# A graph layer on one core: rounds of eight superchunks in pairs, and one two-tensor comparison for five one-hots

### What does this kernel compute?

```python
h = jnp.maximum(_layernorm(x, axis=-1), 0.0)
# _L0_gnn_ref(h, edge_attr_64, edge_weight1, src, dst, W_node, W_review):
h = feat @ W_node.T
rf = review_feat @ W_review.T
m = (h[src_idx] + rf) * edge_w
rst = jax.ops.segment_sum(m, dst_idx, num_segments=N_NODES)
# result
x = x + rst
```

### Which lines change?

A round is now eight superchunks, at positions 3 and 7 gathered and the others picked: twelve rounds and a last part of five, of which two are gathered. There are 75 picked and 26 gathered superchunks instead of 88 and 13. Scatter, hits and weighing take two superchunks in one go; a bank of sums holds two pairs, a pair spreads over 80 + 31 nodes, and there are two `acc` banks. The five `tensor_scalar` comparisons (one scalar per partition) of a picked superchunk become one `tensor_tensor` of 5120 elements against a stored f16 table with runs of 128. The one-hot ring grows from four to six. Gathered superchunks in a pair with a picked one carry four cleared blocks beside their rows.

```diff
-KINDS = [MATMUL, MATMUL, MATMUL, MATMUL, ROWS, MATMUL, MATMUL, MATMUL, MATMUL]
-LAST_KINDS = [ROWS, ROWS] + KINDS[2:]
-SETS = 3
-RING = 4
-ROW_BUFFERS = 2
+KINDS = [MATMUL, MATMUL, MATMUL, ROWS, MATMUL, MATMUL, MATMUL, ROWS]
+LAST_KINDS = [MATMUL, MATMUL, MATMUL, ROWS, ROWS]
+PAIRS = len(KINDS) // 2
+SETS = 2
+PER = PAIRS // SETS
+RUN = 128
...
-        lo_id = sb("lo_id", [P, PARTS], F32)
+        lo_id = sb("lo_id", [P, PARTS, RUN], F16)
...
-        one_hot = sb("one_hot", [P, RING, PARTS, SC], F16)
+        one_hot = sb("one_hot", [P, len(mm_slots), PARTS, SC], F16)
...
-        acc = pb("acc", [P, BANK])
+        acc = [pb(f"acc{u}", [P, BANK]) for u in range(SETS)]
...
             def make_one_hot(i, q):
                 dve.wait_ge(lo_loaded[q], (i + 1) * 32)
-                then, there = earlier(i, q, RING)
-                wait(dve, picked_ready[there], then * HALVES + HALVES)
-                for k in range(PARTS):
-                    last = nc.vector.tensor_scalar(one_hot[:, q % RING, k, :], lo_bc[:, q, :], lo_id[:, k:k + 1],
-                                                   None, ALU.is_equal)
-                last.then_inc(onehot_ready[q], 1)
-            def find_hits(i, j):
-                here = bass.ds(i * len(KINDS) + j, 1)
-                nc.vector.tensor_tensor(hit[:, j, :, :], window[:, :, :],
-                                        near_t[:, here, :].to_broadcast([P, NEAR, TILES]),
-                                        ALU.is_equal).then_inc(hit_ready[j], 1)
-            def weigh(i, j):
-                here = bass.ds(i * len(KINDS) + j, 1)
-                wait(dve, scattered[j], i)
-                dve.wait_ge(hit_ready[j], i + 1)
-                nc.vector.tensor_tensor(S[:, j, :, :].rearrange("p t j -> p j t"), hit[:, j, :, :],
-                                        w_t[:, here, :].to_broadcast([P, NEAR, TILES]),
-                                        ALU.mult).then_inc(S_ready[j], 1)
+                wait(dve, picked_ready[q], i * HALVES)
+                runs = [P, PARTS, SC // RUN, RUN]
+                nc.vector.tensor_tensor(one_hot[:, q, :, :].rearrange("p k (r e) -> p k r e", e=RUN),
+                                        lo_bc[:, q, :].rearrange("p (r e) -> p r e", e=RUN).unsqueeze(1).to_broadcast(runs),
+                                        lo_id[:, :, :].unsqueeze(2).to_broadcast(runs),
+                                        ALU.is_equal).then_inc(onehot_ready[q], 1)
+            def both(table, i, p, n):
+                return table[:, bass.ds(i * len(KINDS) + 2 * p, n), :].rearrange("p s t -> p (s t)").unsqueeze(1).to_broadcast(
+                    [P, NEAR, n * TILES])
+            def find_hits(i, p, n):
+                nc.vector.tensor_tensor(hit[:, p, :, 0:n * TILES], window[:, :, 0:n * TILES], both(near_t, i, p, n),
+                                        ALU.is_equal).then_inc(hit_ready[p], 1)
+            def weigh(i, p, n):
+                wait(dve, scattered[p], i)
+                dve.wait_ge(hit_ready[p], i + 1)
+                nc.vector.tensor_tensor(S[:, p, 0:n * TILES, :].rearrange("p t j -> p j t"), hit[:, p, :, 0:n * TILES],
+                                        both(w_t, i, p, n), ALU.mult).then_inc(S_ready[p], 1)
...
             def make(i, kinds):
                 first_round = isinstance(i, int) and i == 0
-                second_or_later = not first_round
                 for j, kind in enumerate(kinds):
+                    p, n = j // 2, min(2, len(kinds) - j)
                     if first_round and j == 0:
+                        make_one_hot(i, 0)
                         dve.wait_ge(near_table_ready, HALVES)
                         dve.wait_ge(repeats_cleared, 1)
                         dve.wait_ge(place_ready, 1)
-                    find_hits(i, j)
-                    if kind == MATMUL:
+                    if j % 2 == 0:
+                        find_hits(i, p, n)
+                    if kind == MATMUL and not (first_round and j == 0):
                         make_one_hot(i, kinds[:j].count(MATMUL))
-                    weigh(i, j)
-                    if j == 0 and second_or_later:
+                    if j % 2 == 0:
+                        weigh(i, p, n)
+                    if j == 1 and not first_round:
+                        add_acc(i - 1, 0, (i - 2, 1))
+                    if j == 2 and not first_round:
                         gather_set(i - 1, 1)
-                    if j == 2 and second_or_later:
+                    if j == 5 and not first_round:
                         add_acc(i - 1, 1, (i - 1, 0))
-                    if j == 3 and second_or_later:
-                        gather_set(i - 1, 2)
-                    if j == 5 and second_or_later:
-                        add_acc(i - 1, 2, (i - 1, 1))
                     if j == 6:
                         gather_set(i, 0)
-                    if j == 8:
-                        add_acc(i, 0, None if first_round else (i - 1, 2))
...
-            def scatter(i, j, kinds=KINDS):
-                u, q, r = j // PER, kinds[:j].count(MATMUL), kinds[:j].count(ROWS)
-                at = (j % PER) * WIDE
-                width = WIDE if kinds[j] == MATMUL else G
-                if j % PER == 0:
+            def scatter(i, p, kinds=KINDS):
+                u, n = p // PER, min(2, len(kinds) - 2 * p)
+                at = (p % PER) * WIDE
+                width = WIDE if MATMUL in kinds[2 * p:2 * p + n] else G
+                if p % PER == 0:
                     wait(pe, local_ready[u], i)
...
-                for pair in range(GRP // 2):
-                    for c in range(HALVES):
-                        for g in range(2):
-                            t, lane = c * GRP + 2 * pair + g, (2 * c + g) * NEAR
-                            last = nc.tensor.matmul(near_bank[u][lane:lane + NEAR, at:at + width], S[:, j, t, :],
-                                                    V[:, j, t, 0:width], start=(pair == 0), stop=(pair == GRP // 2 - 1),
...
+                for g in range(GRP):
+                    for s in range(n):
+                        for c in range(HALVES):
+                            t, lane = c * GRP + g, (HALVES * s + c) * NEAR
+                            last = nc.tensor.matmul(near_bank[u][lane:lane + NEAR, at:at + width], S[:, p, s * TILES + t, :],
+                                                    V[:, 2 * p + s, t, 0:width], start=(g == 0), stop=(g == GRP - 1),
                                                     skip_group_check=True)
-                last.then_inc(scattered[j], 1)
...
             def products(i, kinds):
                 first_round = isinstance(i, int) and i == 0
-                done = 0
                 for j, kind in enumerate(kinds):
                     if kind == MATMUL:
                         pick(i, kinds[:j].count(MATMUL))
-                        if j == 0 and not first_round:
-                            scatter(i - 1, len(KINDS) - 1)
-                        for ready in range(done, j):
-                            scatter(i, ready)
-                        done = j
                     if j == 0 and not first_round:
+                        scatter(i - 1, PAIRS - 1)
+                    if j > 0 and j % 2 == 0 and kind == MATMUL:
+                        scatter(i, j // 2 - 1)
+                    if j == 2 and not first_round:
                         sum_set(i - 1, 1)
-                    if j == 3 and not first_round:
-                        sum_set(i - 1, 2)
                     if j == 6:
                         sum_set(i, 0)
```

More of the change, by code:

```diff
@@ L17 @@
 NEAR = 32
-FAR = 80
+SLACK = 80
 BLK = 5
@@ L44, in gnn_kernel @@
     STEP = SC * N // E
-    LEAD = (FAR - STEP) // 2
-    SPAN = (PER - 1) * STEP + FAR
+    LEAD = (SLACK - STEP) // 2
+    FAR = SLACK + STEP
+    NP = -(-NS // 2)
     FULL = NS // len(KINDS)
-    REST = LAST_KINDS[:NS - FULL * len(KINDS)]
-    assert REST == [ROWS, ROWS] and SETS == PER == 3 and ROW_BUFFERS >= len(REST)
-    COLS = max((NS - 1) * STEP + FAR, LEAD + N)
+    REST = LAST_KINDS
+    assert FULL * len(KINDS) + len(REST) == NS and NS % 2 == 1
+    COLS = max((NP - 1) * 2 * STEP + FAR, LEAD + N)
     NODES_P = BLK * PARTS
@@ L55, in gnn_kernel @@
     BLOCKS = -(-N // BANK)
-    assert (FULL * len(KINDS) - PER) * STEP - LEAD >= RUNS[-1][0] * NODES_P
+    assert (FULL - 1) * len(KINDS) * STEP - LEAD >= RUNS[-1][0] * NODES_P
     assert LO_ROWS * NODES_P == N and LO_ROWS + 1 <= P and BLK == PARTS
-    assert SETS * SPAN + H <= BANK and PER * WIDE <= BANK
+    assert PER * WIDE <= BANK and (PER - 1) * 2 * STEP + FAR <= BANK - H
     def by_node(a):
@@ L67, in gnn_kernel @@
     row_slots = [j for j, kind in enumerate(KINDS) if kind == ROWS]
-    assert len(mm_slots) % RING == 0 and len(mm_slots) % (BANKS // HALVES) == 0
+    assert len(mm_slots) % (BANKS // HALVES) == 0 and KINDS[1::2].count(ROWS) == len(row_slots)
     with ExitStack() as ctx:
@@ L94, in gnn_kernel @@
```

(134 more changed lines are left out.)

73 lines of the change are left out of this document (30 added, 43 removed).

### Where does the old version spend its time?

The page is one execution under the profiler, slowest core; times in us unless marked ns, Lnnn a source line. Parts: engine busy times, 40 slices in busy tenths (PEclk is TensorE's granted clock), DMA queues, the critical chain, the costliest instruction groups (busy, mean ns, idle before and its releaser), DMA issues.

```text
span 466.6 us, 21468 instructions
## 1 busy us (share of the span) xinstructions
PE 388.2 (83%) x9066; PEld 358.5 (77%) x9066; DVE 294.3 (63%) x823; ACT 90.8 (19%) x192; POOL 167.8 (36%) x119
## 2 busy tenths in 40 slices
PE   2699998599859949967995995898699499879986
PEld 1599998489759949967994994797599389769975
DVE  4588979546906955691693686369169546916811
ACT  5522221112202202211220221122022012202200
POOL 5071170700650281084048018206502800645820
PEclk9989999879959988996997998799599879979985
DMA  4676676725534453462564456246244625633000
GB/s 137 161 172 176 175 181 174 163 53 147 133 72 123 132 142 78 133 152 54 138 143 107 111 136 148 50 138 155 65 127 130 140 53 146 149 65 68 7 6 21
DMA packets 124899, 54.37 MB, mean 117 GB/s; under 512 B 111089, under 2 KB 113128, under 8 KB 124796
## 3 DMA queue, kind: packets, MB, share of 16 engines
q1 hardware_dynamic: 121314, 51.68, 40.9%
q0 software_dynamic: 3328, 0.86, 4.3%
q10 hardware_dynamic: 154, 0.20, 0.1%
HBM read 51.84 MB, written 0.81 MB: 113 GB/s over the span
## 4 chain that ended last, share of the span: by engine, by line
PE 64%; issue 16%; SPq 9%; POOL 5%; DMA 4%; DVE 1%; POOLq 0%
PE picked L697 24%; PE picked L698 24%; PE near L719 10%; POOL V L370 5%; SPq L225 5%; PE acc L733 4%; PE near L768 3%; SPq L275 2%; DMA V<-h_dram,src_now 2%; DMA dst_row<-in_dst_dram 1%; DMA src_now<-src_t 1%; SPq L278 1%; DVE lo_b L473 0%; SPq L219 0%; SPq L265 0%
## 5 line engine op out<-in xcount | busy, mean ns | idle before, releaser
L697 PE MATMUL picked<-h_hi,one_hot 128*128 128x80 f16 x3520 | 289.1, 210 | 46.9 <-issue 42.3
L697 PEld LDWEIGHTS picked<-h_hi,one_hot 128*128 128x128 f16 x3520 | 277.8, 105 | 58.7 <-issue 57.4
L698 PE MATMUL picked<-h_lo,one_hot 128*128 128x80 f16 x3520 | 289.0, 210 | 14.6 <-issue 14.6
L698 PEld LDWEIGHTS picked<-h_lo,one_hot 128*128 128x128 f16 x3520 | 277.8, 105 | 16.2 <-issue 16.2
L370 POOL DMA_INDIRECT V<-h_dram,src_now x104 | 161.8, 1555 | 278.2 <-DMA src_now<-src_t 233.1
L512 DVE TENSOR_SCALAR one_hot<-lo_bc,lo_id 128x1024 f16<-128x1024 f16 x440 | 181.7, 476 | 2.6 <-DMA lo_bc<-lo_b_dram 2.5
L436 ACT ACTIVATE V<-picked 128x320 f32<-128x320 f32 x176 | 76.9, 437 | 349.1 <-PE picked L698 347.4
L560 DVE TENSOR_TENSOR agg<-agg,acc 80x142 f32 (+2 forms) x34 | 10.0, 295 | 147.8 <-PE acc L733 147.8
L719 PE MATMUL near<-V,S 128*32 128x144 f32 (+1 forms) x1616 | 68.1, 292 | 3.3 <-DMA V<-h_dram,src_now 3.3
L526 DVE TENSOR_TENSOR S<-hit,w_t 128x256 f32<-128x256 f16 x101 | 59.9, 595 | 2.1 <-DVE hit L518 2.1
L719 PEld LDWEIGHTS near<-V,S 128*32 128x32 f32 x1616 | 41.3, 112 | 10.5 <-issue 2.2
(11 more groups left out here) (69 smaller groups left out, 52.4 us busy)
## 6 DMA issues: line engine op xcount, KB each, us to landing
V<-in_edge_attr_dram SPq DMA_DIRECT2D x202, 128.0 KB, 3.3
lo_bc<-lo_b_dram SPq DMA_DIRECT2D x88, 250.0 KB
V<-h_dram,src_now POOLq DMA_INDIRECT x104
lo_bc<-lo_b_dram SPq DMA_DIRECT2D x88, 6.0 KB
src_row<-in_src_dram SPq DMA_DIRECT2D x1, 400.0 KB
dst_row<-in_dst_dram SPq DMA_DIRECT2D x1, 400.0 KB
w_row<-in_edge_weight_dram SPq DMA_DIRECT2D x1, 400.0 KB
lo_b_dram<-lo_b SPq DMA_DIRECT2D x1, 384.0 KB
```

What stands on the lines that cost most here:

```text
L697: nc.tensor.matmul(picked(q, c)[:, g, :], edges, h_hi[:, k, :], start=(k == 0), stop=False)
L698: last = nc.tensor.matmul(picked(q, c)[:, g, :], edges, h_lo[:, k, :], start=False, stop=(k == PARTS - 1))
```

### How fast was the old version?

| | |
|---|---|
| time, median of 3 runs | 469.9 us (465.26 to 471.12) |
| the profiled execution | 468.61 us, span 466.6 us |
| granted TensorE clock, mean | 0.888 |
| TensorE matmul busy | 388.2 us (83%) x9066 |
| VectorE busy | 294.3 us (63%) x823 |
| ScalarE busy | 90.8 us (19%) x192 |
| GpSimd busy | 167.8 us (36%) x119 |
| mean share of the DMA engines in use, 130 to 418 us | 0.44 to 0.48 |

### Faster or slower?

New time over old: 1.0701, so slower.

The kernel after takes 502.74 us (497.16 to 503.23, four runs), the kernel before 469.79 us (465.26 to 471.12, four runs). The ratio is 1.0701, interval 1.061 to 1.0792: slower by 7%, although TensorE got 12.6% fewer matmul records (7926 instead of 9066). The ratios here are taken over fast runs alone (a run more than 1.5% above the fastest of its kernel is left out), and are not exactly the quotient of the medians beside them.

A forecast was written before the change was run, and what follows sets the result against it. TensorE was taken to bound the kernel: eleven looped rounds of about 32.2 us cost 354 us, and with all else (66 us before, about -7 and +11 us) about 424 us, 427 us measured; range 413 to 448.

The forecast's parts named there:

- a fixed 15 us of GpSimd: GpSimd's gathers: 8 x 1555 ns plus gaps per gathered superchunk, 30 us a round, hidden if below 32.
- 32 us of TensorE: TensorE's round of eight after the change: 23.2 us of matmul records plus 9 us kept, about 32.2 us.
- VectorE's own price: VectorE: 2.8 us per 5120-element comparison at two f16 elements a cycle; about 26 us a round in all, still hidden.
- the rival of half that rate: VectorE: comparison at one element a cycle, 5.5 us; 42 us a round, about 530 us; slower in all given 0.05.
- The milder rival: GpSimd or VectorE only becomes co-critical: rounds of 34 us, about 447 us; no chance of its own given.
- the 424 us of the sum: Whole span: eleven looped rounds at 354 us plus all else, about 424 us, or 427 us as measured time.
- the start and the end: Outside the looped rounds: 66 us before; first round about -7 us, last part about +11 us.
- TensorE's price: TensorE per round of eight: 616 records at 37.7 ns, 23.2 us, plus 9 us kept, about 32.2 us.
- The count of records: TensorE round of eight: 6 x 80 + 8 x 16 + 8 = 616 matmul records, 23.2 us.
- The 9 us a round of pause and low clock: TensorE: of the old round's 9.8 us of starting pause and lower granted clock, 9 us kept for the new round.

### Why was the prediction wrong?

The forecast was 427 us (413 to 448) and faster with a chance of 0.90; it measured 502.74 us, 7% slower.

**Main cause, and the step that failed.** The prediction took the eight gather instructions of a superchunk as a fixed 15 us of GpSimd (8 x 1555 ns and gaps), 30 us a round, and hid them under 32 us of TensorE; VectorE's comparison it priced by its own length alone and called it hidden. But the two engines are tied: a gather instruction that starts while VectorE runs a comparison with two tensor inputs makes next to no headway until that is over. 66 of the 208 gathers started inside one, and none of them took less than 2.28 us; unhindered ones took 0.94. The mean was 1875 ns, so two gathered superchunks were 16 x (1.875 + 0.30) = 34.8 us of a round of 36.4 us, the scatters waited 124.3 us for rows, and GpSimd set the time: start 24.3 us, 208 x 2.175 = 452 us, 6 us of longer pauses, and a tail of 12 us. The proof that it is this one instruction: with only the five one-tensor comparisons put back, the kernel took 401.98 us and the gather 1343 ns. With the two-tensor comparison alone in the kernel before, it took 485.32 us against 469.49 us, and the gather went from 1555 to 2276 ns.

**Kind, not length.** One tensor_scalar comparison of the same 5120 outputs took VectorE 2873 ns, a little longer than the 2816 ns of the tensor_tensor one, and left the gather at 1115 ns and the kernel at 349.31 us. (It compares with the first id only.) Cutting the two-tensor comparison into five raised VectorE's time to 3410 ns a superchunk and brought 26 us back, 477.13 us, with gathers at 1780 ns: shorter instructions help a little. With four fifths of the two-tensor comparison left out it was one run of 355.3 us and 1162 ns.

The Trainium skill, SBUF — State Buffer, section "Who interferes with whom", has the rule: a VectorE instruction with two inputs in SBUF contends with a GpSimd instruction that reads SBUF. The traces agree, and the gather does read its indices from SBUF: 1875 ns on the mean beside such comparisons, 1115 ns beside the one-tensor comparison of the same length. The same section infers that tensor_tensor does not stall descriptor generation. Here the instruction of an indirect DMA was held all the same; whether that was in reading its indices or in writing its descriptors, no run tells. That it is the second SBUF input and not another trait of the instruction was not tried on its own either (a table in PSUM would be the test).

**The old mean already held the effect.** An unhindered gather took 0.94 us in every trace; the 1555 ns of the kernel before was an average over hindered and free ones, with one gathered superchunk a round. Its own timeline (GpSimd, below) showed a 5.63 us gather beside 0.94 us ones, and I read past it. A mean of that sort can't be carried over to another mix of neighbours.

```profile
164.11 0.94 POOL L370 DMA_INDIRECT V<-h_dram,src_now  x1 [0.30 <-issue]
165.36 5.63 POOL L370 DMA_INDIRECT V<-h_dram,src_now  x1 [0.31 <-issue]
```

**VectorE's own price was right.** 2.8 us was forecast for the comparison and 2816 ns measured, 1.8 elements a ns; the rival of half that rate (5.5 us, 530 us in all) did not come. The time came out on its side by another way. The milder rival, GpSimd or VectorE co-critical at 34 us a round and 447 us, named the right engine among its two and was too small: 36.4 us a round. That is 46 of the 71 us by which the span of 495.4 us passed the 424 us of the sum. The other 25 us are the start and the end, 95 us in place of 70: the sum took them as TensorE left them, though gathers pace those too. GpSimd starts its first at 24.3 us and then never pauses for long.

**TensorE's price was too high.** The count of records (616 a round) and 37.7 ns each were right: with the one long one-tensor comparison 1060 records took 40.00 us at full clock, 37.7 ns. The 9 us a round of pause and low clock that I kept did not belong to the new round. That kernel ran a round in 24.0 us (first gathers at 74.9 and 291.0 us, nine rounds between), against 32.2 forecast. So the rest of the change is worth more than forecast (427 of 469.9 us would be 0.91): with the five scalar comparisons the kernel took 0.8506 of the time before (0.8423 to 0.8589), and even there gathers at 1343 ns made the scatters wait 50.0 us for rows. How much of that is the shorter TensorE work, the pairs or the lost pause was not taken apart.

### What carries over to other kernels?

Before exchanging one VectorE instruction for another of equal length, look at what GpSimd does beside it: a comparison with two tensor inputs made the indirect gathers beside it 1.4 to 1.7 times as long on the mean here (2276 against 1555 ns, 1875 against 1343 and 1115 ns), one with a scalar per partition did so much less. When a mean duration is far above the shortest records of the same instruction, lay the other engines' timelines beside the long ones before using the mean as a price. And put more work on an engine only after pricing it next to the instructions that it will then run beside.

### What did the runs show of the hardware that was not expected?

- TensorE's pause at the start of a round is gone with the shorter round. In the kernel before, the first picks sat idle 42.3 us in 9 places with nothing to wait for (waits of the kernel before, below), and still did so with the two-tensor comparison alone (41.5 us). In all kernels with rounds of eight superchunks such an idle time of the pick's matmuls is no longer among the waits, even with 7 picked superchunks, and instruction fetches fall from 97 packets to 16 (17 with 7 picked). A TensorE round of 802 records had it, one of 696 had not. The Trainium skill, Runtime: NRT & Kernel Launch, section "Instruction fetch mechanics", says that a taken branch to a place outside the window of instructions held on the engine stalls until it is fetched. The two packet counts agree with that. That the pause was such a fetch was not tried on its own, and the size of the window was not measured here.

```profile
PE picked L697 <- issue: 42.3, 9, 5.5
```

- The scalar comparison is not harmless in every form: five of 1024 elements (478 ns each, 2.1 elements a ns) left the gather at 1343 ns, one of 5120 with a broadcast input (2873 ns, 1.8 elements a ns) at 1115 ns. The faster form holds GpSimd somewhat, though it runs 0.5 us a superchunk less: 24 gathers that started inside a short scalar comparison, with no two-tensor instruction over them, took 1.04 to 1.31 us, and the 107 such gathers of the long one 0.94 to 0.95 us.
- In the kernel with the long scalar comparison VectorE is busy 40.00 of 40 us and TensorE 39.57; the clock was granted in full in that window, and 0.87 in the same window of the kernel after, where TensorE stops for 10 us of 40.
